# Moving the member counts' inverse from GpSimd to VectorE in a fused four-layer graph network

## The chip, the cores and the metric

The kernel runs on one NeuronCore of a Trainium2 chip. The metric is the device time of one execution in microseconds (us). The kernel before takes 1412.4 us (median of 3 runs, 1411.93 to 1412.66). Below, PE is TensorE, DVE is VectorE, ACT is ScalarE, POOL is GpSimd, and SP is the engine whose queue issues all DMAs. Lines written L592 are lines of the kernel before.

## The reference

128 independent graphs, each with 128 nodes and 256 features, pass through four residual layers. Cut to what matters:

```python
h = relu(layernorm(x)); x = x + L0(h, adj)     # hypergraph convolution 256->512, relu, layernorm, 512->256
h = relu(layernorm(x)); x = x + L1(h, adj)     # normalised graph convolution, tanh
h = relu(layernorm(x)); x = x + L2(h, adj)     # pairwise scores, tanh, leaky, exp, weighted sum
h = relu(layernorm(x)); x = x + L3(h, adj)     # three graph convolutions

# inside L0's hypergraph_conv:
H  = (adj != 0)
xw = einsum('ncd,hd->nch', x, W)
Dn = einsum('nce,ne->nc', H, w);  Dn = where(Dn > 0, 1 / Dn, 0)
Be = H.sum(axis=1);               Be = where(Be > 0, 1 / Be, 0)
out = Dn * (H @ (Be * (H^T @ xw))) + b
```

`Be`, one over the number of members of each hyperedge, is what the change is about. Every node has an edge to itself, so each count is at least 1.

## The kernel before, in words

Graphs go through the core in 16 groups of 8. A group is four streams, A to D, of two graphs each (J = 2), so a tile such as `RES_A` holds 128 nodes by two graphs by 256 features, and a tile such as `ST_A[:, BE, :]` holds one number per node and graph, 128 by 2. In all there are 64 passages of a stream.

The same steps are done for each stream, and the streams are a quarter of a period apart. What each engine does in which order is a table of slots: `DVE_SLOTS`, `POOL_SLOTS` and so on give each step a nominal time in a period of 88, stream number i is put 22 i later, and `ordered` sorts the whole. A slot beyond 88 is done one group later. Nothing else orders an engine's work: it takes its steps strictly in that order, and each step waits on semaphores for what it reads. The slots of one engine are not on the clock of another. `run` writes the first group out, then a loop over groups 1 to 15 whose waits compare with registers, then the leftovers.

The front of a stream works like this. DVE's `T` (L562) turns the adjacency into 0 and 1 (`HT`) and accumulates the counts `CNT`. POOL's `TB` (`members_share`, L748) adds a tiny number and raises to the power -1, which gives `BE`. ACT's `B` (L424) scales `HT` by `BE` into `BHT`, PE's `G` (L311) multiplies `HT` and `BHT`, ACT copies the result (L432), and DVE's `DA` to `DD` (L569 to L587) take the degrees from it. Meanwhile DVE's `X` and `XA` (L551, L559) take mean and variance of the input, POOL's `N0` (L726 to L738) makes scale and shift, and ACT's `H0` (L414) applies them.

Every feature product is made in three passes (L366 and L373): ACT copies a PSUM bank rounded into `UHI` (L445), DVE subtracts to get the rest `ULO` (L592), and PE multiplies `UHI` with both parts of the weight and then `ULO` with the high part (L373). So each product ends in a short chain PE, ACT, DVE, PE. The steps named `2W`, `3W`, `5W` below are such products.

In the attention layer DVE's `3L` (L648, the leaky step, both operands the same SBUF tile `AE`) is followed by ACT's exponential (L480), by DVE's sums `3R` (L660) and by `3E` (L654). POOL adds residuals with operations over 512 numbers per node: `RX` (L764), `RB` (L770), `X3` (L789), and `2A` (L780, twice 256).

The setup of the constant weights hangs on steps of the first stream: `run` takes a table from (stream, step) to a function that is called behind that step in the first group. `first_weights` (L504) scales ones by columns, makes `W2G`, and splits the first weight (L501). It waits for DMAs of the weights and for ACT's rounding.

Of the kernel before, what the change touches and what calls it, by code (L numbers as in the profile page):

```python
# [9 lines left out]
P = 128  # L10
J = 2
STREAMS = ("A", "B", "C", "D")
LN_EPS = 1e-5
TINY = 1.1754944e-38
# [12 lines left out]
DVE_SLOTS = {  # L27
# [5 lines left out]
POOL_SLOTS = {  # L33
    "TB": 22.80, "N0": 23.21, "DI": 32.53, "RX": 35.58, "RB": 43.38, "NZ": 46.54, "RH": 50.72, "AT": 51.59, "N1": 53.29,
    "2A": 68.84, "N2": 70.77, "2S": 75.24, "N3": 94.85, "X3": 99.95}
# [14 lines left out]
PE_ORDER, ACT_ORDER, DVE_ORDER, POOL_ORDER, SP_ORDER = map(ordered, (PE_SLOTS, ACT_SLOTS, DVE_SLOTS, POOL_SLOTS, SP_SLOTS))  # L50


def program(nc, xs, adj_t, adj_r, w1t, w2t, l1w, l2w, l2wt, l3w1, l3w2, l3w3, cols, b1, b2, l1b, l3b1, l3b2, l3b3, out):
# [6 lines left out]
    with ExitStack() as ctx:  # L60
        def sb(name, shape, dt=F32):
            return ctx.enter_context(nc.sbuf_tensor(name, shape, dt))
# [4 lines left out]
        def sem(name, s=""):  # L67
            key = f"{name}_{s}" if name in PER_STREAM else name
            if key not in sems:
                sems[key] = ctx.enter_context(nc.semaphore(key))  # L70
            return sems[key]
# [21 lines left out]
        JUNK = sb("JUNK", [P, J, P])  # L93
        MONE, MHALF, SMALL, EPS = (sb(n, [P, J if n != "SMALL" else 2 * J]) for n in ("MONE", "MHALF", "SMALL", "EPS"))
        EIGHTH, LEAST = SMALL[:, 0:J], SMALL[:, J:2 * J]

# [401 lines left out]
        def _(dve):  # L498
# [45 lines left out]
            def stats(src, tag, ready=None):  # L544
                def f(s, c, k):
                    if ready is None:
                        dve.wait_ge(sem("x_loaded", s), c["dma"])
                    for j in range(J):
                        if ready is not None:
                            dve.wait_ge(sem(ready), c["v"][j])  # L550
                        last = nc.vector.bn_stats(BN[s][:, j, :], src[s][:, j, :])  # L551
                    last.then_inc(sem("bn" + tag), 1)
                return f

            def aggregate(tag):
                def f(s, c, k):
                    dve.wait_ge(sem("bn" + tag), c["n1"])
                    for j in range(J):
                        nc.vector.bn_aggr(MV[s][:, j, :], BN[s][:, j, :]).then_inc(sem("mv" + tag), 2)  # L559
                return f  # L560

            def members(s, c, k):  # L562
# [4 lines left out]
                last.then_inc(sem("ht_ready"), 1)  # L567

            def degrees(s, c, k):  # L569
                dve.wait_ge(sem("diagonal_loaded", s), c["dma"])  # L570
                dve.wait_ge(sem("cG"), c["n1"])
                nc.vector.tensor_scalar(ST[s][:, DNM, :], DNS[s], TINY, None, ALU.max).then_inc(sem("dnm"), 1)
                nc.vector.scalar_tensor_tensor(ST[s][:, DG1, :], DIAG[s][:, :], 0.0, DGH[s], ALU.is_equal, ALU.add)\
                    .then_inc(sem("deg_ready"), 1)
# [106 lines left out]
            def last_out(s, c, k):  # L681
# [4 lines left out]

            parts = {"X": stats(X, "0"), "XA": aggregate("0"), "T": members, 
                     "DA": degrees, "DB": degrees_inverse, "DC": degrees_positive, "DD": shift_scale, "0W": hidden,
# [5 lines left out]
            dve.wait_ge(sem("ones_ready"), 1)  # L694
            run(dve, DVE_ORDER, parts, {("A", "XA"): first_weights, ("A", "0U"): centred_weights, ("A", "0S"): last_weights})

        @block.gpsimd
        def _(pool):
            for s in STREAMS:
                nc.gpsimd.memset(BHT[s][:, :, P + 1], 1.0)  # L700
            nc.gpsimd.memset(ONES[:, :], 1.0).then_inc(sem("ones_ready"), 1)
            nc.gpsimd.memset(EIGHTH, 0.125)
            nc.gpsimd.memset(EPS[:, :], LN_EPS)
# [3 lines left out]
            nc.gpsimd.memset(MONE[:, :], -1.0)  # L707
            nc.gpsimd.memset(LEAST, TINY)
            nc.gpsimd.memset(MHALF[:, :], -0.5).then_inc(sem("mhalf_ready"), 1)
# [37 lines left out]

            def members_share(s, c, k):  # L748

                pool.wait_ge(sem("ht_ready"), c["n1"])  # L750
                nc.gpsimd.tensor_tensor(ST[s][:, CNM, :], ST[s][:, CNT, :], LEAST, ALU.add).then_inc(sem("cnm"), 1)
                pool.wait_ge(sem("cnm"), c["n1"])
                nc.gpsimd.tensor_tensor(ST[s][:, BE, :], ST[s][:, CNM, :], MONE[:, :], ALU.pow).then_inc(sem("be_ready"), 1)

            def gcn_degrees(s, c, k):
# [27 lines left out]
            def node_scores(s, c, k):  # L783
                pool.wait_ge(sem("s_ready"), c["n1"])
                nc.gpsimd.tensor_tensor(ST[s][:, S8, :], ST[s][:, SC, :], EIGHTH, ALU.mult).then_inc(sem("s8_ready"), 1)

            def last_bias(s, c, k):
                pool.wait_ge(sem("h3_ready"), c["v"][J - 1])
                nc.gpsimd.tensor_tensor(RES[s][:, :, :], RES[s][:, :, :], pair(L3B3[:, :]), ALU.add).then_inc(sem("x3b_ready"), 1)  # L789

            parts = {"N0": norm("0"), "TB": members_share, "AT": with_loops, "DI": gcn_degrees, "RX": rest_x, "RB": rest_b2, "RH": rest_h,
                     "NZ": norm("z"), "N1": norm("1", DINV), "2A": gcn_add, "N2": norm("2"), "2S": node_scores, "N3": norm("3"),
# [43 lines left out]
```

## Time and profile before

| | |
|---|---|
| median of 3 runs | 1412.4 us |
| the profiled execution | 1411.93 us, of it a span of 1410.1 us |
| granted TensorE clock, mean | 0.995 of full speed |
| busy, share of the span | PE 97%, PE weight loads 94%, DVE 87%, ACT 70%, POOL 71% |
| busiest parts of the chain that ended last | PE lines L366 37%, L331 24%, L373 19% |

The shares are averages over three stages. In the first 70 us the pipeline fills, one stream behind another; then comes the long regular part; in the last 70 us it drains. Idle time of an engine costs something only where PE waits for it in the end. Times in timelines are counted from the start of the span. An "idle before" in brackets names what ended the wait. A line of the timeline marked x2 is two instructions together.

### The profile page before, as it was taken

What the parts mean: (1) busy time and instruction counts of PE and PEld (TensorE: products, weight loads), DVE (VectorE), ACT (ScalarE), POOL (GpSimd) and SP (SyncE); (2) the same over time, 40 slices, a digit from 0 to 9 for tenths busy, and PEclk for the clock granted to TensorE, in tenths of its full rate; (3) what the DMA queues carried; (4) which work ended last, traced back from release to release, by engine and by line L of the source; (5) the groups of instructions that cost most, each with busy time, mean ns of one, the idle gap of its engine ahead of it and who ended that gap; (6) DMA issues with size and microseconds to landing.
All of it is one profiled execution on the core that took longest, in us unless ns stands there. A gap on an engine that the chain in (4) does not pass through costs nothing.

```text
span 1410.1 us, 34586 instructions
## 1 busy us (share of the span) xinstructions
PE 1373.2 (97%) x10900; PEld 1324.9 (94%) x10900; DVE 1227.0 (87%) x3873; ACT 981.3 (70%) x2312; POOL 997.7 (71%) x2005
## 2 busy tenths in 40 slices
PE   4899999999999999999999999999999999999997
PEld 3799999999999999999999999999999999999996
DVE  5788898898898898898898898898898898898884
ACT  3577777777776777777776777776777777777763
POOL 3677777777777777777777777777777777777751
PEclk8999999999999999999999999999999999999999
DMA  6011121111111111111111111111111111111100
GB/s 190 2 42 36 46 52 34 44 52 34 45 52 34 45 52 34 45 52 33 45 52 32 46 52 31 47 52 31 47 52 30 48 52 29 49 52 31 33 20 23
DMA packets 83079, 62.70 MB, mean 44 GB/s; under 512 B 40304, under 2 KB 65520, under 8 KB 83056
## 3 DMA queue, kind: packets, MB, share of 16 engines
q1 hardware_dynamic: 83056, 62.43, 16.2%
q8 instruction: 11, 0.18, 0.1%
q14 instruction: 12, 0.10, 0.0%
HBM read 45.62 MB, written 16.78 MB: 44 GB/s over the span
## 4 chain that ended last, share of the span: by engine, by line
PE 95%; DVE 2%; POOL 1%; ACT 1%; issue 0%; DMA 0%; SPq 0%; DVEq 0%; POOLq 0%
PE BANK L366 29%; PE BANK L331 24%; PE BANK L373 15%; PE WIDE L366 8%; PE WIDE L342 8%; PE WIDE L373 4%; PE BANK L358 2%; PE BANK L316 2%; PE BANK L385 2%; DMA W<-in_w1t 0%; PE WIDE L279 0%; DVE BN_A L551 0%; POOL LN_A L730 0%; DVE WLO1W L501 0%; DVE BN_C L551 0%
## 5 line engine op out<-in xcount | busy, mean ns | idle before, releaser
L445 ACT ACTIVATE UHI_B<-BANK 128x512 fp32r<-128x512 f32 x96 | 57.2, 596 | 44.8 <-PE BANK L331 44.8
L592 DVE TENSOR_TENSOR ULO_D<-BANK,UHI_D 128x512 fp32r<-128x512 f32 x96 | 66.0, 687 | 24.3 <-ACT UHI_D L445 23.6
L445 ACT ACTIVATE UHI_C<-BANK 128x512 fp32r<-128x512 f32 x96 | 57.2, 596 | 42.1 <-PE BANK L331 42.1
L445 ACT ACTIVATE UHI_D<-BANK 128x512 fp32r<-128x512 f32 x96 | 57.2, 596 | 40.9 <-PE BANK L331 40.9
L445 ACT ACTIVATE UHI_A<-BANK 128x512 fp32r<-128x512 f32 x96 | 57.2, 596 | 40.2 <-PE BANK L331 40.2
L592 DVE TENSOR_TENSOR ULO_C<-BANK,UHI_C 128x512 fp32r<-128x512 f32 x96 | 65.9, 687 | 19.4 <-ACT UHI_C L445 18.7
L592 DVE TENSOR_TENSOR ULO_A<-BANK,UHI_A 128x512 fp32r<-128x512 f32 x96 | 66.0, 687 | 16.1 <-ACT UHI_A L445 15.7
L592 DVE TENSOR_TENSOR ULO_B<-BANK,UHI_B 128x512 fp32r<-128x512 f32 x96 | 65.9, 687 | 14.6 <-ACT UHI_B L445 13.9
L480 ACT ACTIVATE BANK<-BANK 128x256 f32<-128x256 f32 x64 | 23.6, 368 | 63.5 <-DVE BANK L648 63.5
L726 POOL TENSOR_TENSOR LN_D<-MV_D,EPS 128x2 f32<-128x2 f32 x80 | 15.6, 195 | 63.7 <-DVE MV_D L559 63.7
L726 POOL TENSOR_TENSOR LN_A<-MV_A,EPS 128x2 f32<-128x2 f32 x80 | 15.7, 196 | 60.4 <-DVE MV_A L559 60.4
L730 POOL TENSOR_TENSOR LN_B<-LN_B,MHALF 128x2 f32<-128x2 f32 x80 | 55.8, 698 | 1.3
L730 POOL TENSOR_TENSOR LN_A<-LN_A,MHALF 128x2 f32<-128x2 f32 x80 | 55.7, 696 | 1.3
L730 POOL TENSOR_TENSOR LN_C<-LN_C,MHALF 128x2 f32<-128x2 f32 x80 | 55.7, 696 | 1.3
L730 POOL TENSOR_TENSOR LN_D<-LN_D,MHALF 128x2 f32<-128x2 f32 x80 | 55.7, 696 | 1.3
L331 PE MATMUL BANK<-T_D,H_D 128*128 128x128 f32 x384 | 52.0, 278 | 1.6 <-ACT H_D L485 1.4
L414 ACT ACTIVATE H_A<-RES_A,LN_A 128x256 f32<-128x256 f32 x96 | 52.0, 591 | 2.0 <-POOL LN_A L738 2.0
L414 ACT ACTIVATE H_D<-RES_D,LN_D 128x256 f32<-128x256 f32 x96 | 52.1, 592 | 1.9 <-POOL LN_D L738 1.9
L331 PE MATMUL BANK<-T_C,H_C 128*128 128x128 f32 x384 | 51.9, 278 | 0.9 <-ACT H_C L485 0.7
L726 POOL TENSOR_TENSOR LN_B<-MV_B,EPS 128x2 f32<-128x2 f32 x80 | 15.8, 198 | 52.1 <-DVE MV_B L559 52.1
L414 ACT ACTIVATE H_C<-RES_C,LN_C 128x256 f32<-128x256 f32 x96 | 52.0, 591 | 0.9 <-POOL LN_C L738 0.9
L414 ACT ACTIVATE H_B<-RES_B,LN_B 128x256 f32<-128x256 f32 x96 | 52.1, 592 | 0.5 <-POOL LN_B L738 0.5
(501 smaller groups left out, 5940.7 us busy)
## 6 DMA issues: line engine op xcount, KB each, us to landing
X_A<-in_xs SPq DMA_DIRECT2D x16, 256.0 KB, 2.9
X_B<-in_xs SPq DMA_DIRECT2D x16, 256.0 KB, 2.8
X_C<-in_xs SPq DMA_DIRECT2D x16, 256.0 KB, 2.8
X_D<-in_xs SPq DMA_DIRECT2D x16, 256.0 KB, 2.9
out_rows<-O_A SPq DMA_DIRECT2D x16, 256.0 KB, 2.0
out_rows<-O_B SPq DMA_DIRECT2D x16, 256.0 KB, 2.1
out_rows<-O_C SPq DMA_DIRECT2D x16, 256.0 KB, 2.1
out_rows<-O_D SPq DMA_DIRECT2D x16, 256.0 KB, 2.1
```

The lines of the kernel that those rows point to most:

```text
L316: last = nc.tensor.matmul(bank(s, "G")[:, j * (P + 2):(j + 1) * (P + 2)], HT[s][:, j, :], BHT[s][:, j, :], start=True, stop=True)
L331: last = nc.tensor.matmul(bank(s, step)[:, at:at + P], lhs[s][:, j, m * P:(m + 1) * P], rhs(s, j), start=True, stop=True)
L342: last = nc.tensor.matmul(bank(s, "1U")[:, j, m * P:(m + 1) * P], Z[s][:, j, m * P:(m + 1) * P], GZ[s][:, j, :], start=True, stop=True)
L358: nc.tensor.matmul(to[:, :], SHARES[:, :], BIAS[step][:, :, :], start=True, stop=False)
L366: nc.tensor.matmul(dst, UHI[s][:, at[m]:at[m] + P], w[:, m, :], start=(w is lo and m == 0 and not biased), stop=False)
L373: last = nc.tensor.matmul(dst, ULO[s][:, at[m]:at[m] + P], hi[:, m, :], start=False, stop=(m == chunks - 1 and (j == J - 1 or not biased)))
L385: last = nc.tensor.matmul(bank(s, "3S")[:, j * P:(j + 1) * P], part[s][:, j:j + 1].to_broadcast([P, P]), IDENTR[:, :], start=(part is SHI) ...
L414: nc.scalar.activation(dst[s][:, j, :], src[s][:, j, :], ACT.Relu, bias=LN[s][:, NB, j:j + 1], scale=LN[s][:, RSTD, j:j + 1]).then_inc(sem ...
L445: nc.scalar.activation(UHI[s][:, 0:J * D], bank(s, step)[:, :], ACT.Copy).then_inc(sem(f"c{step}"), 1)
L592: nc.vector.tensor_tensor(ULO[s][:, 0:J * D], bank(s, step)[:, :], UHI[s][:, 0:J * D].bitcast(F32), ALU.subtract).then_inc(sem(f"l{step}"), 1)
L726: nc.gpsimd.tensor_tensor(ve, MV[s][:, :, 1], EPS[:, :], ALU.add).then_inc(sem("ve" + tag), 1)
L730: nc.gpsimd.tensor_tensor(rstd, ve, MHALF[:, :], ALU.pow)\
```

## The change

The power on POOL is taken out, and two small DVE instructions, a maximum with 1.0 (`TC`) and a reciprocal (`TB`), are put in. The constant tile `LEAST` goes. The call of `first_weights` moves with the names: it now hangs behind `("A", "TB")`, where it hung behind `("A", "XA")`.

```diff
 DVE_SLOTS = {
-    "T": 1.35, "X": 1.84, "XA": 3.92, "DA": 7.12, ...
+    "T": 1.35, "X": 1.84, "TC": 2.52, "TB": 3.72, "XA": 3.92, "DA": 7.12, ...
 POOL_SLOTS = {
-    "TB": 22.80, "N0": 23.21, ...
+    "N0": 23.21, ...
...
+            def members_some(s, c, k):
+                dve.wait_ge(sem("ht_ready"), c["n1"])
+                nc.vector.tensor_scalar(ST[s][:, CNM, :], ST[s][:, CNT, :], 1.0, None, ALU.max).then_inc(sem("cnm"), 1)
+
+            def members_share(s, c, k):
+                dve.wait_ge(sem("cnm"), c["n1"])
+                nc.vector.reciprocal(ST[s][:, BE, :], ST[s][:, CNM, :]).then_inc(sem("be_ready"), 1)
...
-            run(dve, DVE_ORDER, parts, {("A", "XA"): first_weights, ("A", "0U"): centred_weights, ("A", "0S"): last_weights})
+            run(dve, DVE_ORDER, parts, {("A", "TB"): first_weights, ("A", "0U"): centred_weights, ("A", "0S"): last_weights})
...
-            nc.gpsimd.memset(LEAST, TINY)
...
-            def members_share(s, c, k):
-
-                pool.wait_ge(sem("ht_ready"), c["n1"])
-                nc.gpsimd.tensor_tensor(ST[s][:, CNM, :], ST[s][:, CNT, :], LEAST, ALU.add).then_inc(sem("cnm"), 1)
-                pool.wait_ge(sem("cnm"), c["n1"])
-                nc.gpsimd.tensor_tensor(ST[s][:, BE, :], ST[s][:, CNM, :], MONE[:, :], ALU.pow).then_inc(sem("be_ready"), 1)
```

The other changed lines only rename the constant `EIGHTH`.

**DVE, the very first instructions.** Before (`MV_A` is the mean and variance of stream A's input, `SPREAD`, `W2G` and `WLO0W` are `first_weights`):

```order
L565 TENSOR_SCALAR HT_A,ST_A<-TF_A 128x128 x2
L551 BN_STATS BN_A<-X_A 128x6 x2
L559 BN_AGGR MV_A<-BN_A 128x2 x2
L507 TENSOR_SCALAR SPREAD<-ONES,COLS 128x128 x4
L509 TENSOR_SCALAR SPREAD<-ONES,COLS 128x128 x2
L512 CAST IDENTR<-IDENT 128x128
L515 TENSOR_SCALAR W2G<-W,COLS 128x256 x4
L501 TENSOR_TENSOR WLO0W<-W,WHI0W 128x1024
L572 TENSOR_SCALAR ST_A<-G_A 128x2
```

In the changed kernel (its lines have other numbers):

```order
L564 TENSOR_SCALAR HT_A,ST_A<-TF_A 128x128 x2
L550 BN_STATS BN_A<-X_A 128x6 x2
L570 TENSOR_SCALAR ST_A<-ST_A 128x2
L574 RECIPROCAL ST_A<-ST_A 128x2
L506 TENSOR_SCALAR SPREAD<-ONES,COLS 128x128 x4
L508 TENSOR_SCALAR SPREAD<-ONES,COLS 128x128 x2
L511 CAST IDENTR<-IDENT 128x128
L514 TENSOR_SCALAR W2G<-W,COLS 128x256 x4
L500 TENSOR_TENSOR WLO0W<-W,WHI0W 128x1024
L558 BN_AGGR MV_A<-BN_A 128x2 x2
L579 TENSOR_SCALAR ST_A<-G_A 128x2
```

The aggregate of stream A's statistics now stands behind all of `first_weights`.

**DVE, around the front of stream D, in the first group** (in the loop it is the same, with instructions that count registers between). The neighbours belong to stream A's attention (`Z_A` are the sums of L660, `AE_A` is L654) and to stream C's first product (`Z_C`). Before:

```order
L648 SCALAR_TENSOR_TENSOR BANK<-AE_A 128x256
L565 TENSOR_SCALAR HT_D,ST_D<-TF_D 128x128 x2
L551 BN_STATS BN_D<-X_D 128x6 x2
L660 SCALAR_TENSOR_TENSOR Z_A,ST_A<-BANK,R_A 128x128 x2
L654 TENSOR_TENSOR AE_A<-BANK,T_A 128x256
L608 SCALAR_TENSOR_TENSOR Z_C<-WIDE,ST_C,B 128x512 x2
L559 BN_AGGR MV_D<-BN_D 128x2 x2
L592 TENSOR_TENSOR ULO_B<-BANK,UHI_B 128x512
```

In the changed kernel:

```order
L655 SCALAR_TENSOR_TENSOR BANK<-AE_A 128x256
L564 TENSOR_SCALAR HT_D,ST_D<-TF_D 128x128 x2
L550 BN_STATS BN_D<-X_D 128x6 x2
L667 SCALAR_TENSOR_TENSOR Z_A,ST_A<-BANK,R_A 128x128 x2
L570 TENSOR_SCALAR ST_D<-ST_D 128x2
L661 TENSOR_TENSOR AE_A<-BANK,T_A 128x256
L615 SCALAR_TENSOR_TENSOR Z_C<-WIDE,ST_C,B 128x512 x2
L574 RECIPROCAL ST_D<-ST_D 128x2
L558 BN_AGGR MV_D<-BN_D 128x2 x2
L599 TENSOR_TENSOR ULO_B<-BANK,UHI_B 128x512
```

The maximum stands between the sums and `AE_A`, the reciprocal between `Z_C` and the aggregate. The same holds for the other streams with the names turned.

**POOL, first group, between stream B's residual and stream C's layer norm.** Before (`SMALL` holds the tiny constant, `MONE` the exponent -1):

```order
L764 TENSOR_TENSOR RES_B<-TMP_B,X_B 128x512
L770 TENSOR_TENSOR RES_B<-RES_B,B 128x512
L751 TENSOR_TENSOR ST_C<-ST_C,SMALL 128x2
L753 TENSOR_TENSOR ST_C<-ST_C,MONE 128x2
L726 TENSOR_TENSOR LN_C<-MV_C,EPS 128x2
L728 TENSOR_TENSOR LN_C<-MV_C,MONE 128x2
```

In the changed kernel:

```order
L763 TENSOR_TENSOR RES_B<-TMP_B,X_B 128x512
L769 TENSOR_TENSOR RES_B<-RES_B,B 128x512
L732 TENSOR_TENSOR LN_C<-MV_C,EPS 128x2
L734 TENSOR_TENSOR LN_C<-MV_C,MONE 128x2
L736 TENSOR_TENSOR LN_C<-LN_C,MHALF 128x2
```

The two instructions between the residual and the layer norm's scale are gone. PE, ACT and SP keep their order.

## Rows read from the trace of the kernel before

**Rows 1.** Busy time by stretch: us of each engine, PEclk, DMA share, GB/s.

```profile
33.00:38.00 5.00, 4.54 (x21) 4.54 (x22) 0.78 (x2) 2.01 (x5) 2.60 (x3) 0.50 0.00 0
50.00:68.00 18.00, 14.72 (x102) 12.74 (x101) 15.49 (x50) 13.08 (x34) 14.46 (x29) 1.00 0.00 0
88.00:1320.00 1232.00, 1232.00 (x9902) 1195.21 (x9902) 1105.49 (x3498) 884.94 (x2095) 903.66 (x1806) 1.00 0.16 43
```

**Rows 2.** Timeline of the start: start, duration, engine, line, tiles, idle before.

```profile
4.88 0.25 DVE L559 BATCH_NORM_AGGREGATE MV_A<-BN_A 128x2 f32<-128x6 f32 x2
6.28 0.20 POOL L738 TENSOR_TENSOR LN_A<-LN_A 128x2 f32<-128x2 f32 x1
...
10.33 1.08 ACT L414 ACTIVATE H_A<-X_A,LN_A 128x256 f32<-128x256 f32 x2
11.06 2.05 PE L331 MATMUL BANK<-G_A,H_A 128*128 128x128 f32 x8 [1.05 <-ACT H_A L414]
11.21 0.17 DVE L572 TENSOR_SCALAR ST_A<-G_A 128x2 f32<-128x2 f32 x1
```

**Rows 3.** Timeline, PE's first hidden product.

```profile
33.46 3.78 PE L342 MATMUL WIDE<-GZ_A,Z_A 128*128 128x128 f32 x16 [4.04 <-ACT GZ_A L461]
```

**Rows 4.** Timeline of the fill, POOL and what follows it on ACT.

```profile
47.77 0.19 POOL L751 TENSOR_TENSOR ST_C<-ST_C,SMALL 128x2 f32<-128x2 f32 x1
48.05 0.70 POOL L753 TENSOR_TENSOR ST_C<-ST_C,MONE 128x2 f32<-128x2 f32 x1
...
54.46 1.09 ACT L414 ACTIVATE H_A<-RES_A,LN_A 128x256 f32<-128x256 f32 x2 [0.39 <-POOL LN_A L738]
```

**Rows 5.** Timeline, small DVE instructions and POOL's running at the same time.

```profile
50.97 0.63 DVE L572 TENSOR_SCALAR ST_C<-G_C 128x2 f32<-128x2 f32 x1 [0.83 <-ACT G_C L432]
...
59.79 0.43 DVE L648 SCALAR_TENSOR_TENSOR BANK<-AE_A 128x256 f32<-128x256 f32 x1
...
728.17 0.73 POOL L743 TENSOR_TENSOR AT_B<-HT_B,OFFDIAG 128x256 f32<-128x256 f32 x1
728.20 0.73 DVE L638 CAST SHI_A<-ST_A 128x2 fp32r<-128x2 f32 x1
```

**Rows 6.** Timeline of one stream's place in the regular part.

```profile
733.29 1.29 POOL L789 TENSOR_TENSOR RES_D<-RES_D,L3B 128x512 f32<-128x512 f32 x1
...
733.39 1.48 DVE L648 SCALAR_TENSOR_TENSOR BANK<-AE_A 128x256 f32<-128x256 f32 x1
...
736.25 1.29 POOL L764 TENSOR_TENSOR RES_C<-TMP_C,X_C 128x512 f32<-128x512 f32 x1 [1.67 <-ACT TMP_C L439]
736.27 0.41 DVE L654 TENSOR_TENSOR AE_A<-BANK,T_A 128x256 f32<-128x256 f32 x1
...
738.53 0.69 DVE L592 TENSOR_TENSOR ULO_B<-BANK,UHI_B 128x512 fp32r<-128x512 f32 x1 [0.37 <-ACT UHI_B L445]
...
740.02 0.39 PE L373 MATMUL BANK<-WHI2W,ULO_B 128*128 128x256 f32 x2
...
740.33 0.68 DVE L592 TENSOR_TENSOR ULO_D<-BANK,UHI_D 128x512 fp32r<-128x512 f32 x1
...
741.63 0.40 PE L373 MATMUL BANK<-WHI5W,ULO_D 128*128 128x256 f32 x2
...
742.21 1.43 POOL L780 TENSOR_TENSOR RES_B<-RES_B,TMP_B 128x256 f32<-128x256 f32 x2
...
743.71 0.17 DVE L572 TENSOR_SCALAR ST_D<-G_D 128x2 f32<-128x2 f32 x1 [1.04 <-ACT G_D L432]
743.79 0.15 DVE L573 SCALAR_TENSOR_TENSOR ST_D<-DIAG_D,G_D 128x2 f32<-128x2 f32 x1
```

**Rows 7.** Timeline of the fill around stream D's front and PE's last wait.

```profile
61.59 1.29 POOL L764 TENSOR_TENSOR RES_C<-TMP_C,X_C 128x512 f32<-128x512 f32 x1
...
63.84 0.69 DVE L592 TENSOR_TENSOR ULO_B<-BANK,UHI_B 128x512 fp32r<-128x512 f32 x1 [0.34 <-ACT UHI_B L445]
...
67.58 0.48 PE L366 MATMUL BANK<-WLO3W,UHI_A 128*128 128x256 f32 x2 [0.83 <-DVE ULO_A L592]
```

More of the change, by code:

```diff
@@ L33 @@
 POOL_SLOTS = {
-    "TB": 22.80, "N0": 23.21, "DI": 32.53, "RX": 35.58, "RB": 43.38, "NZ": 46.54, "RH": 50.72, "AT": 51.59, "N1": 53.29,
+    "N0": 23.21, "DI": 32.53, "RX": 35.58, "RB": 43.38, "NZ": 46.54, "RH": 50.72, "AT": 51.59, "N1": 53.29,
     "2A": 68.84, "N2": 70.77, "2S": 75.24, "N3": 94.85, "X3": 99.95}
@@ L93, in program @@
         JUNK = sb("JUNK", [P, J, P])
-        MONE, MHALF, SMALL, EPS = (sb(n, [P, J if n != "SMALL" else 2 * J]) for n in ("MONE", "MHALF", "SMALL", "EPS"))
-        EIGHTH, LEAST = SMALL[:, 0:J], SMALL[:, J:2 * J]
+        MONE, MHALF, EIGHTH, EPS = (sb(n, [P, J]) for n in ("MONE", "MHALF", "EIGHTH", "EPS"))
         def per_stream(name, *shape, dt=F32):
@@ L685, in last_out @@
                 nc.vector.tensor_tensor(O[s][:, :, :], bank(s, "6W")[:, :], RES[s][:, :, :], ALU.add).then_inc(sem("c6W"), 1)
-            parts = {"X": stats(X, "0"), "XA": aggregate("0"), "T": members,
+            parts = {"X": stats(X, "0"), "XA": aggregate("0"), "T": members, "TC": members_some, "TB": members_share,
                      "DA": degrees, "DB": degrees_inverse, "DC": degrees_positive, "DD": shift_scale, "0W": hidden,
@@ L701, in _ @@
             nc.gpsimd.memset(ONES[:, :], 1.0).then_inc(sem("ones_ready"), 1)
-            nc.gpsimd.memset(EIGHTH, 0.125)
+            nc.gpsimd.memset(EIGHTH[:, :], 0.125)
             nc.gpsimd.memset(EPS[:, :], LN_EPS)
@@ L784, in node_scores @@
                 pool.wait_ge(sem("s_ready"), c["n1"])
-                nc.gpsimd.tensor_tensor(ST[s][:, S8, :], ST[s][:, SC, :], EIGHTH, ALU.mult).then_inc(sem("s8_ready"), 1)
+                nc.gpsimd.tensor_tensor(ST[s][:, S8, :], ST[s][:, SC, :], EIGHTH[:, :], ALU.mult).then_inc(sem("s8_ready"), 1)
             def last_bias(s, c, k):
@@ L789, in last_bias @@
                 nc.gpsimd.tensor_tensor(RES[s][:, :, :], RES[s][:, :, :], pair(L3B3[:, :]), ALU.add).then_inc(sem("x3b_ready"), 1)
-            parts = {"N0": norm("0"), "TB": members_share, "AT": with_loops, "DI": gcn_degrees, "RX": rest_x, "RB": rest_b2, "RH": rest_h,
+            parts = {"N0": norm("0"), "AT": with_loops, "DI": gcn_degrees, "RX": rest_x, "RB": rest_b2, "RH": rest_h,
                      "NZ": norm("z"), "N1": norm("1", DINV), "2A": gcn_add, "N2": norm("2"), "2S": node_scores, "N3": norm("3"),
```

2 rows, old and new, of the table DVE_SLOTS are left out of this document.

## The prediction

> **What bounds the kernel now.** I read the busy time by stretch first, then the timeline where PE waits, then one stream's place in the regular part. From 88 to 1320 us PE is busy for all 1232 us, at the full clock, while DVE is busy 1105 and POOL 904 [rows 1]. So here PE sets the time, and POOL, the engine that is relieved, has 27% to spare. PE waits only in the fill and the drain: between 50 and 68 us it is busy 14.7 of 18 us [rows 1], and its last wait of the fill ends at 67.58 [rows 7]. Whatever happens up to there shifts the end by what it shifts that point. Whatever happens behind it counts only if it makes PE wait where it did not. That second kind is multiplied by up to 64 stream passages, so I look at DVE's timeline, not at sums.
>
> **Removed on POOL.** Each passage loses an addition and a power: 47.77 to 48.75, so 1.0 us [rows 4]. In the regular part POOL waits 1.67 us for ACT ahead of the residual [rows 6], and PE never waits: worth nothing. In the fill it is worth something at one place. POOL runs without a pause from the residuals of B over these two to the residual of A, and ACT then waits 0.39 us for it at 54.46 [rows 4]. If POOL comes up to 1.0 us earlier, I take that wait away, as ACT's own work ends there: -0.39.
>
> **The setup, moved with the names.** Before, stream A's statistics are aggregated at 4.88, POOL's last step on them starts at 6.28 and ends at 6.48, and ACT normalises from 10.33, PE starting on it at 11.06 after a wait of 1.05 [rows 2]. Now the aggregate stands behind all of `first_weights`. That setup waits for its own weight DMAs, and the instruction that followed it before started at 11.21 [rows 2]. The aggregate takes that place, POOL's chain of 1.60 us (4.88 to 6.48) ends at 12.81, ACT starts at about 12.84 instead of 10.33, and PE at 13.57: +2.51. Does it reach 67.58? PE runs its setup products in order behind this one, DVE waits for them and then splits the remaining weights and aggregates A's hidden statistics without a pause, and PE's next work of A, at 33.46, waits 4.04 us for that [rows 3]. I see no slack on that chain. Bounds: 0, if something else held 33.46, to 2.51. I take 2.51.
>
> PE's clock can move this. It is at 1.2 GHz (0.50) from 33 to 38 [rows 1], after PE's pause. The pause ahead of the first product grows from 1.05 to 3.56 us, and the rise may come sooner or later behind either start. If the 3.78 us of matmuls from 33.46 [rows 3] ran at 2.4 GHz, 1.9 would be saved, and as much more at the low level would cost 1.9. I take 0 and keep -1.9 and +1.9 for the range.
>
> **Added on DVE.** Two instructions of 128x2 per passage. An instruction of the same kind, the maximum of L572, is followed after 0.08 us and takes 0.17 [rows 6]. At 0.08 each the pair is 0.16. In the start it comes once on the chain, in stream B: +0.16. In the regular part it stands ahead of a wait of 0.37 for ACT [rows 6], which hides it.
>
> But the maximum has a second price. The same L572 took 0.63 at 50.97, and the equally small cast of L638 0.73, ending with a POOL operation that had started 0.03 us before it (728.17, 728.20) [rows 5]. The leaky step L648 takes 0.43 alone [rows 5] and 1.48 where a POOL operation started 0.10 before it and ended at 734.58 [rows 6]. So such a DVE instruction stands still until a running POOL operation ends. The new maximum falls exactly on such a start. It follows the sums, so it can begin at 736.27 at the earliest, where `AE_A` now begins. POOL's 1.29 us residual begins at 736.25 [rows 6]. Both times hang on the end of L648, so the distance is the same for each stream. Lower bound 0.08, upper bound the whole residual. I take held: until 737.54, and what follows on DVE is late by 1.2.
>
> What is late next: `AE_A`, then `Z_C`, then the rest `ULO_B`. The wait of 0.37 takes part of it, so with both instructions `ULO_B` is late by 1.2 + 0.16 - 0.37, about 0.95, and starts at about 739.45. It ends at 740.14. PE starts on a rest about 0.14 after it ends, so at 740.28 instead of 740.02: 0.26 of waiting. `ULO_D`, 0.92 late, ends at 740.33 + 0.92 + 0.68 = 741.93, and PE reaches it at 742.07 instead of 741.63 [rows 6]: 0.45 in all for this passage. At 743.71 DVE waits 1.04 for ACT [rows 6], which takes up the rest.
>
> Does it recur each time? In a delayed passage POOL's L780, from 742.21 [rows 6], is late by about 0.9, so L572 behind it meets it, as at 50.97. DVE stays some 0.3 behind PE, and POOL's next chain too. Then the POOL operation at 733.29 comes 0.3 later, while the leaky step at 733.39 is brought back by DVE's waits. Their distance is only 0.10 [rows 6], so now the leaky step comes first and takes 0.43 instead of 1.48. DVE is 1 us ahead, and that passage has no wait. The next one starts level again. So I expect every second passage to pay: 59 passages (all but the first five) by 0.45 by one half = 13.3.
>
> The Trainium skill, in "SBUF — State Buffer", section "Who interferes with whom", says that DVE and GpSimd share a pair of ports under an exclusive lock, that a `tensor_scalar` can take it, and that issue order decides who blocks. By issue order a maximum that came first would pass and cost nothing, which is the third rival below. The trace agrees with the lock in its 0.63 and 1.48.
>
> In the fill the same meets stream D's front: POOL's residual at 61.59 covers the maximum (near 61.6), `ULO_B` at 63.84 had waited only 0.34 [rows 7], so it is late by 1.2 + 0.16 - 0.34, about 1.0. Up to PE's last wait at 67.58, which is for DVE, nothing gives it back: +0.95.
>
> **Sum.** -0.39 + 2.51 + 0.16 + 0.95 + 13.3 = 16.5. The profiled execution took 1411.93 (span 1410.1 and 1.8 around it), which is 0.5 under the median. That gives 1428.4 against the profile and 1428.9 against the median; I say 1428.9.
>
> **The rivals.** A change under 0.2% (2.8 us) can't be told from none here.
>
> First, no passage recovers: the leaky step is never first, each of the 59 pays 0.45. 3.2 + 26.6 = 29.8, so 1442. For it: DVE is busy 90% of the regular part, so small delays lose their cover. Against: the distance of 0.10 is small.
>
> Second, on the other side, not slower: the maximum is held, yet POOL's relief pays more than the setup costs. It decides if the clock rises one stretch sooner at 33.46 (-1.9) and both waits at 54.46 and 58 shrink (-1.0 for the whole of POOL's 1.0 us instead of 0.39), while the regular part hides the hold: 2.51 + 0.16 - 1.9 - 1.0 = -0.2, so 1412.2, and faster only if the setup's shift is partly absorbed. For it: POOL is on the chain in the fill. Against: PE has no idle time to give back behind 67.58.
>
> Third, the maximum gets in ahead of the residual, 0.02 us away, or the hold is covered. Then DVE pays 0.16 under a wait of 0.37, and only the setup is left: 2.51 + 0.16 - 0.39 = 2.3, so 1414.7. For it: 0.02 us is less than start times can be trusted. Against: the cast was held at 0.03, each time.
>
> **How the numbers follow.** Forecast 0.48; no recovery 0.20; maximum first or hold covered 0.26; relief wins 0.06. The third case is within 0.2% mostly, but with the clock's +1.9 it passes 2.8 us in a fourth of it. Slower: 0.48 + 0.20 + 0.07 = 0.75. Same: 0.19 of the third and 0.02 of the last: 0.21. Faster: 0.04. The range reaches from the lower part of the third case, 1414.0, to just short of the no-recovery case, 1441.0, leaving some 0.2 outside. For the forecast alone 1421 to 1436, as a third or all but a fifth of the passages pay.
>
> **What the profile after would show.** The maximum's mean: about 1.3 us if held, 0.17 if not. PE's busy time short of the stretch between 90 and 1300, with waits named after DVE at the L373 of `2W` and `5W`, if the hold reaches it. The leaky step alternating between 0.43 and 1.48 if passages recover. Stream A's aggregate near 11.2, ACT's first normalise near 12.8. A's hidden product near 36 instead of 33.46. The forecast is wrong if the maximum stays at 0.17, or if it is held and PE still never waits.

## The result, and the profile after

The changed kernel takes 1437.3 us (median of 4 runs, 1436.98 to 1437.62) against 1412.2 for the kernel before on the same chip (4 runs, 1411.75 to 1412.66). The ratio is taken over all 21 executions of the changed kernel (1434.15 to 1437.62, median 1435.6). It is 1.0166, with a 95% interval of 1.0153 to 1.0178: slower by 23 us or so. The four alone would give 25.2. The prediction was 1428.9, with a range from 1414.0 to 1441.0. The profiled execution took 1435.79 us, with a span of 1433.8 and a clock of 0.995, as before.

Busy time of the whole span of the changed kernel, from the head of its page:

```profile
PE 1392.3 (97%) x10900; PEld 1331.7 (93%) x10900; DVE 1287.9 (90%) x4001; ACT 990.5 (69%) x2312; POOL 947.7 (66%) x1876
```

Busy time by stretch, same kernel, same columns as [rows 1]:

```profile
33.00:42.00 9.00, 4.80 (x22) 4.80 (x23) 4.12 (x13) 2.27 (x5) 3.53 (x5) 0.50 0.00 0
50.00:68.00 18.00, 14.66 (x102) 12.65 (x100) 15.51 (x54) 12.49 (x31) 13.59 (x26) 1.00 0.01 2
90.00:1340.00 1250.00, 1250.00 (x9890) 1200.67 (x9889) 1162.39 (x3609) 893.06 (x2094) 857.66 (x1685) 1.00 0.15 43
```

PE is still busy for every microsecond of the regular part, at the full clock. Yet it gets through fewer matmuls: 9890 in 1250 us, 7.91 per us, where [rows 1] have 9902 in 1232, 8.04 per us. The same work takes longer, and the profile counts it as busy.

The start, to be read against [rows 2, 3]. Timeline: start, duration, engine, line, tiles, and in brackets the idle time before and what ended it:

```profile
4.72 0.15 DVE L570 TENSOR_SCALAR ST_A<-ST_A 128x2 f32<-128x2 f32 x1
...
10.28 1.14 DVE L514 TENSOR_SCALAR W2G<-W,COLS 128x256 f32<-128x256 f32 x4 [2.05 <-DMA TMP_D<-in_l2wt]
11.33 1.22 DVE L500 TENSOR_TENSOR WLO0W<-W,WHI0W 128x1024 fp32r<-128x1024 f32 x1
12.47 0.24 DVE L558 BATCH_NORM_AGGREGATE MV_A<-BN_A 128x2 f32<-128x6 f32 x2
14.20 1.09 ACT L413 ACTIVATE H_A<-X_A,LN_A 128x256 f32<-128x256 f32 x2 [4.15 <-POOL LN_A L744]
...
37.20 3.78 PE L341 MATMUL WIDE<-GZ_A,Z_A 128*128 128x128 f32 x16 [5.12 <-ACT GZ_A L460]
```

The aggregate of A stands behind the setup, as the order said. It comes at 12.47 and not at 11.21, since the setup itself is late: DVE waits 2.05 for the weight DMA. Before, it waited 0.41 at the same place:

```profile
9.03 1.14 DVE L515 TENSOR_SCALAR W2G<-W,COLS 128x256 f32<-128x256 f32 x4 [0.41 <-DMA TMP_D<-in_l2wt]
```

The product of [rows 3] starts at 37.20, which is 3.74 later.

One passage of the regular part. The maximum is L570, the leaky step L655, the rests `ULO` L599, PE's feature products L365 and L372, its product `G` L315; L788, L763, L769 and L779 are POOL's X3, RX, RB and 2A:

```profile
596.96 1.29 POOL L788 TENSOR_TENSOR RES_A<-RES_A,L3B 128x512 f32<-128x512 f32 x1
597.07 1.48 DVE L655 SCALAR_TENSOR_TENSOR BANK<-AE_B 128x256 f32<-128x256 f32 x1
...
599.93 1.28 POOL L763 TENSOR_TENSOR RES_D<-TMP_D,X_D 128x512 f32<-128x512 f32 x1 [1.67 <-ACT TMP_D L438]
599.95 1.29 DVE L570 TENSOR_SCALAR ST_A<-ST_A 128x2 f32<-128x2 f32 x1
601.15 0.41 DVE L661 TENSOR_TENSOR AE_B<-BANK,T_B 128x256 f32<-128x256 f32 x1
...
603.02 0.65 DVE L599 TENSOR_TENSOR ULO_C<-BANK,UHI_C 128x512 fp32r<-128x512 f32 x1
603.72 0.50 PE L372 MATMUL BANK<-WHI2W,ULO_C 128*128 128x256 f32 x2
604.78 0.67 DVE L599 TENSOR_TENSOR ULO_A<-BANK,UHI_A 128x512 fp32r<-128x512 f32 x1
605.51 0.50 PE L372 MATMUL BANK<-WHI5W,ULO_A 128*128 128x256 f32 x2
606.29 0.67 DVE L599 TENSOR_TENSOR ULO_B<-BANK,UHI_B 128x512 fp32r<-128x512 f32 x1
606.56 0.61 PE L315 MATMUL BANK<-BHT_A,HT_A 128*128 128x130 f32 x4
607.11 0.47 PE L365 MATMUL BANK<-WLO3W,UHI_B 128*128 128x256 f32 x2
```

The maximum starts 0.02 us behind POOL's residual and lasts as long as it, 1.29 us. The reader can follow the delay down: `AE_B` starts 1.20 later than where it would have followed the sums, the rests have no wait for ACT left ahead of them, and the first two rests are used (L372) by pairs of matmuls that last 0.50 where [rows 6] have 0.39 and 0.40. The first rest starts 5.95 behind the leaky step; in [rows 6] it is 5.14, so it is 0.8 late. No idle time stands ahead of any of these matmuls. A short wait inside a product shows as a longer matmul, and as matmuls that come further apart: 3W starts 0.55 behind the start of L315. Before, it was 0.37:

```profile
742.57 0.61 PE L316 MATMUL BANK<-BHT_D,HT_D 128*128 128x130 f32 x4
742.94 0.49 PE L366 MATMUL BANK<-WLO3W,UHI_A 128*128 128x256 f32 x2
```

The first matmul of 3W does not read the rest. But it writes the PSUM bank that DVE subtracts `ULO_B` from, and so it has to wait until that subtraction is done. It follows 0.15 behind its end, at 606.96.

The leaky step and POOL's X3 in the passages around it. In every fourth the leaky step comes first:

```profile
575.94 0.42 DVE L655 SCALAR_TENSOR_TENSOR BANK<-AE_A 128x256 f32<-128x256 f32 x1
576.01 1.50 POOL L788 TENSOR_TENSOR RES_D<-RES_D,L3B 128x512 f32<-128x512 f32 x1
...
618.61 1.29 POOL L788 TENSOR_TENSOR RES_B<-RES_B,L3B 128x512 f32<-128x512 f32 x1
618.71 1.48 DVE L655 SCALAR_TENSOR_TENSOR BANK<-AE_C 128x256 f32<-128x256 f32 x1
640.26 1.29 POOL L788 TENSOR_TENSOR RES_C<-RES_C,L3B 128x512 f32<-128x512 f32 x1
640.36 1.48 DVE L655 SCALAR_TENSOR_TENSOR BANK<-AE_D 128x256 f32<-128x256 f32 x1
661.89 0.42 DVE L655 SCALAR_TENSOR_TENSOR BANK<-AE_A 128x256 f32<-128x256 f32 x1
661.96 1.50 POOL L788 TENSOR_TENSOR RES_D<-RES_D,L3B 128x512 f32<-128x512 f32 x1
```

It is the passage of stream A each time. DVE's lines between 100 and 1340 us, with count, sum, mean ns and idle time before:

```profile
L655 DVE SCALAR_TENSOR_TENSOR BANK<-AE_C 128x256 f32<-128x256 f32 x15 | 22.9, 1527 | 0.0
...
L570 DVE TENSOR_SCALAR ST_C<-ST_C 128x2 f32<-128x2 f32 x15 | 19.4, 1291 | 0.0
...
L655 DVE SCALAR_TENSOR_TENSOR BANK<-AE_A 128x256 f32<-128x256 f32 x14 | 5.9, 423 | 0.0
```

**Where the time went.** The distance from one leaky step to the next is the length of a passage, and I use it below as the measure of every kernel. There are 59 such distances between the third leaky step and the 62nd. Before, they add up to 1248.6 us, 21.16 each. After, to 1268.1: 15 short ones of 21.14 and 44 long ones of 21.61. That is +19.5: 44 times 0.45, less 0.3 by which the short ones are below 21.16. Up to the second leaky step (81.33, before at 77.34) the changed kernel has lost 4.0, and behind the 62nd 0.2. The three make up the 23.7 us by which the spans differ.

### The profile page after: what moved, and what is told of

Read it like the earlier page. It is cut to its first block, busy times and chain, and to the rows that moved or that the text cites. A ratio compares the mean times of both kernels' runs of the same rounds, so it can differ in the third digit from the quotient of the medians.

```text
span 1433.8 us, 34585 instructions
## 1 busy us (share of the span) xinstructions
PE 1392.3 (97%) x10900; PEld 1331.7 (93%) x10900; DVE 1287.9 (90%) x4001; ACT 990.5 (69%) x2312; POOL 947.7 (66%) x1876
## 4 chain that ended last, share of the span: by engine, by line
PE 95%; DVE 2%; ACT 1%; issue 0%; DMA 0%; POOL 0%; SPq 0%; DVEq 0%; POOLq 0%
PE BANK L365 29%; PE BANK L330 24%; PE BANK L372 15%; PE WIDE L365 8%; PE WIDE L341 8%; PE WIDE L372 4%; PE BANK L357 2%; PE BANK L315 2%; PE BANK L384 2%; DMA TMP_D<-in_l2wt 0%; PE WIDE L278 0%; DVE BN_B L550 0%; DVE BN_C L550 0%; ACT UHI_D L444 0%; PE WIDE L284 0%
## 5 line engine op out<-in xcount | busy, mean ns | idle before, releaser
L599 DVE TENSOR_TENSOR ULO_D<-BANK,UHI_D 128x512 fp32r<-128x512 f32 x96 | 65.2, 680 | 18.7 <-ACT UHI_D L444 18.0
L599 DVE TENSOR_TENSOR ULO_A<-BANK,UHI_A 128x512 fp32r<-128x512 f32 x96 | 65.2, 680 | 12.3 <-ACT UHI_A L444 11.8
L599 DVE TENSOR_TENSOR ULO_C<-BANK,UHI_C 128x512 fp32r<-128x512 f32 x96 | 65.1, 678 | 11.1 <-ACT UHI_C L444 9.3
L599 DVE TENSOR_TENSOR ULO_B<-BANK,UHI_B 128x512 fp32r<-128x512 f32 x96 | 65.7, 684 | 10.4 <-ACT UHI_B L444 8.5
L732 POOL TENSOR_TENSOR LN_C<-MV_C,EPS 128x2 f32<-128x2 f32 x80 | 15.8, 197 | 77.7 <-DVE MV_C L558 77.7
```

Source lines behind the costliest of these rows:

```text
L599: nc.vector.tensor_tensor(ULO[s][:, 0:J * D], bank(s, step)[:, :], UHI[s][:, 0:J * D].bitcast(F32), ALU.subtract).then_inc(sem(f"l{step}"), 1)
L732: nc.gpsimd.tensor_tensor(ve, MV[s][:, :, 1], EPS[:, :], ALU.add).then_inc(sem("ve" + tag), 1)
```

## Experiments

Ratios are to the kernel before, run beside each on the same chip, with their 95% intervals.

### Is it the maximum that costs the regular part?

**The maximum ahead of the sums.** Only its slot is changed, so that it comes about 0.4 us ahead of POOL's residual.

```diff
-    "T": 1.35, "X": 1.84, "TC": 2.52, "TB": 3.72, ...
+    "T": 1.35, "X": 1.84, "TC": 2.00, "TB": 3.72, ...
```

> The changed kernel with the maximum's slot 2.00 instead of 2.52, so that it stands ahead of the sums and about 0.4 us ahead of POOL's residual. Same work on each engine. Theory (only the hold behind the residual costs in the regular part): the maximum takes 0.1 to 0.2 us, passages are 21.16 us apart again, and the time is 1412.2 + 3.7 - 0.5 (POOL's relief in the fill) = 1415.4. Rival (DVE's load does it, 64 times two more instructions at 90% busy): still above 1430.

Measured: 1416.3 us, ratio 1.0023 (1.0013 to 1.0033). One passage of it, DVE and POOL:

```profile
612.21 0.14 DVE L570 TENSOR_SCALAR ST_B<-ST_B 128x2 f32<-128x2 f32 x1
...
612.61 1.29 POOL L763 TENSOR_TENSOR RES_A<-TMP_A,X_A 128x512 f32<-128x512 f32 x1 [1.68 <-ACT TMP_A L438]
```

The same instruction, 0.40 us ahead of the residual, takes 0.14 us. The loss of the regular part is gone: the passages are 21.18.

This kernel shows one thing more. The maximum is not held here, and still the leaky step comes first at stream A in 6 of the 15 groups of the regular part. In the other 9 the two start within 0.01. One of the six:

```profile
652.05 0.42 DVE L655 SCALAR_TENSOR_TENSOR BANK<-AE_A 128x256 f32<-128x256 f32 x1
652.06 1.57 POOL L788 TENSOR_TENSOR RES_D<-RES_D,L3B 128x512 f32<-128x512 f32 x1
```

**No maximum at all.** Every count is at least 1, so the reciprocal can be taken of the counts themselves.

```diff
-                nc.vector.tensor_scalar(ST[s][:, CNM, :], ST[s][:, CNT, :], 1.0, None, ALU.max).then_inc(sem("cnm"), 1)
...
-                nc.vector.reciprocal(ST[s][:, BE, :], ST[s][:, CNM, :]).then_inc(sem("be_ready"), 1)
+                nc.vector.reciprocal(ST[s][:, BE, :], ST[s][:, CNT, :]).then_inc(sem("be_ready"), 1)
```

> The changed kernel without the maximum: the reciprocal is taken of the counts themselves, which are all at least 1. Theory: the reciprocal is not held (0.15 us), so as with the maximum moved, 1415.4. Rival (any small DVE instruction at this place costs): above 1425, half of the loss.

Measured: 1416.5, ratio 1.0023 (1.0014 to 1.0033), passages of 21.18. A maximum that isn't held is as cheap as none. At 0.40 us ahead the maximum has ended before the residual starts, so the two never overlap. The leaky step and X3 do overlap, in either order: 0.10 behind, the leaky step takes 1.48; 0.07 ahead (575.94 above), it takes 0.42 and X3 grows from 1.29 to 1.50. This agrees with the Trainium skill, "SBUF — State Buffer", section "Who interferes with whom", which says that issue order decides which of the two blocks.

### What is the setup worth?

**The setup moved, on the kernel before.** `first_weights` is hung behind `("A", "X")`, which puts it ahead of A's aggregate as the change does.

```diff
-            run(dve, DVE_ORDER, parts, {("A", "XA"): first_weights, ...
+            run(dve, DVE_ORDER, parts, {("A", "X"): first_weights, ...
```

> The kernel before, with first_weights hooked behind X, and nothing else: no work moves between engines. Theory: 1412.2 + 3.7 = 1415.9. Rival (the shift is hidden behind 67 us): 1412.

Measured: 1416.4, ratio 1.0023 (1.0014 to 1.0032). Its hidden product:

```profile
36.55 3.78 PE L342 MATMUL WIDE<-GZ_A,Z_A 128*128 128x128 f32 x16 [4.05 <-ACT GZ_A L461]
```

It comes 3.09 later than in [rows 3], and the kernel takes 3.3 longer (2.0 to 4.5 by the interval): a shift of the fill passes on to the end about one for one. Not closer than that: between 50 and 68 us the granted clock of this profile is 0.91, where both the kernel before and the changed one have 1.00, and PE's product of stream B there takes 2.88 for 2.05.

**The setup put back, on the changed kernel.**

```diff
-            run(dve, DVE_ORDER, parts, {("A", "TB"): first_weights, ...
+            run(dve, DVE_ORDER, parts, {("A", "XA"): first_weights, ...
```

> The changed kernel, with first_weights hooked behind XA again. Theory (the setup's shift and the hold are separate terms that add up): about 1433.6, 3.7 us under the changed kernel's 1437.3, since A's hidden product came 3.74 us later in the profile (33.46 to 37.20). Its maximum still takes about 1.3 us in the regular part. Rival (the fill's shift only sets the phases of the regular part and is taken up there): within 1 us of 1437.

Measured: 1434.9 (1432.7 to 1437.5 in 5 runs), ratio 1.0157 (1.0143 to 1.0170). The product starts at 33.84, and the passages are those of the change, 15 short and 44 long, 1268.1 in sum. So the hold costs 22 us by itself. Putting the setup back should have gained 3.7. The profiled spans differ by 3.1 (1430.7, 1433.8), but the ratios only by 0.0009, some 1.3 us, with intervals that overlap. The two parts, 21.8 and 3.3, add up to 25.1, and the change costs 23.4 by its ratio. That they simply add is in keeping with the intervals and not shown more closely.

**Both out: no maximum, setup back.** The two edits together. What is left of the change is POOL's relief and the reciprocal.

> The changed kernel without the maximum and with first_weights behind XA. Theory: only POOL's relief in the fill is left, 0.3 to 0.5 us under before. Rival (POOL's relief pays in the regular part too): more than 2 us under before.

Measured: 1411.6, ratio 0.9999 (0.9990 to 1.0008). POOL is busy 943.6 us of this span against 997.7 before, and the time is that of before. Its relief is worth nothing that can be measured, which by the interval is less than 1.4 us.

### Does the hold cost because DVE has no slack there?

**POOL's X3 behind the residual.** The changed kernel with X3 at 103.00 instead of 99.95. POOL then does it right after the residual RX and not ahead of it, so nothing holds the leaky step. The maximum is still held.

```diff
-    "2A": 68.84, "N2": 70.77, "2S": 75.24, "N3": 94.85, "X3": 99.95}
+    "2A": 68.84, "N2": 70.77, "2S": 75.24, "N3": 94.85, "X3": 103.00}
```

> The changed kernel with POOL's slot X3 103.00 instead of 99.95: the operation that holds the leaky step (L789 of before) now stands behind the residual. Theory (the loss is what DVE can't cover): the leaky step takes 0.43 in each passage, the maximum is still held for about 1.3, but DVE is 1.05 us earlier, so passages are 21.16 apart and the time is 3 us over before. Rival (a hold costs PE whatever stands ahead of it): 20 us or more over before.

Measured: 1415.4, ratio 1.0026 (1.0016 to 1.0036), passages of 21.18. One of them:

```profile
588.01 0.42 DVE L655 SCALAR_TENSOR_TENSOR BANK<-AE_B 128x256 f32<-128x256 f32 x1
...
589.81 1.29 POOL L763 TENSOR_TENSOR RES_D<-TMP_D,X_D 128x512 f32<-128x512 f32 x1 [1.87 <-ACT TMP_D L438]
589.82 1.30 DVE L570 TENSOR_SCALAR ST_A<-ST_A 128x2 f32<-128x2 f32 x1
591.06 1.28 POOL L788 TENSOR_TENSOR RES_A<-RES_A,L3B 128x512 f32<-128x512 f32 x1
```

The maximum is held as long as ever, 1.30 us, and costs nothing, because the leaky step gives back 1.06 (0.42 for 1.48). It is not the held instruction that costs 22 us but the second hold within 3 us on an engine that had 0.37 to spare.

**The same with the setup back.**

> The changed kernel with POOL's bias residual X3 at slot 103.00 (so the leaky step is not held and DVE has 1 us of slack) and first_weights hung behind (A, XA) again. The maximum is still held for 1.2 to 1.3 us. If the two losses of the change are just the uncovered hold and the setup, this takes what the kernel before takes, 1412 (the X3 kernel alone took 1415.4 and the setup 3.3 of it): 1411.5 to 1413. If POOL's relief is worth anything it would show here as less than 1411.

Measured: 1412.8, ratio 0.9994 (0.9985 to 1.0003), passages of 21.17. Both losses are undone with the maximum still held, and again there is no gain from POOL's relief.

### The parts alone on the kernel before, and a surprise

Here nothing reads the result of the added instruction, POOL keeps its own pair, and the setup stays.

**A maximum added.**

```diff
+        SCRATCH = sb("SCRATCH", [P, J])
         MONE, MHALF, SMALL, EPS = (sb(n, ...
...
-    "T": 1.35, "X": 1.84, "XA": 3.92, ...
+    "T": 1.35, "X": 1.84, "TC": 2.52, "XA": 3.92, ...
...
+                nc.vector.tensor_scalar(SCRATCH[:, :], ST[s][:, CNT, :], 1.0, None, ALU.max)
```

> The kernel before with a maximum of the counts into a scratch tile added on DVE at slot 2.52; nothing reads it, POOL keeps its power, the setup stays. Theory (the hold alone makes the regular part's loss): 1.3 us for the added instruction, about 44 of 59 passages longer by 0.5, so 21 us more than before plus up to 1 in the fill. Rival (taking the two POOL instructions out shifts the phases and is needed for the loss): under 5 us more than before.

Measured: 1441.7, ratio 1.0212 (1.0196 to 1.0227), passages of 21.65. That is 29.7 us and not the 21 to 22 expected.

**A reciprocal added in the same place**, by the same edit:

```diff
+                nc.vector.reciprocal(SCRATCH[:, :], ST[s][:, CNT, :])
```

> The kernel before with a reciprocal of the counts into a scratch tile added at the same place. Theory: 0.15 us, not held, and the same time as before within 0.5 us. Rival (a small DVE instruction costs whatever it is): more than 5 us over before.

Measured: 1420.9, ratio 1.0066 (1.0051 to 1.0082), where no change was expected. One passage, DVE and POOL:

```profile
740.57 1.29 POOL L769 TENSOR_TENSOR RES_C<-TMP_C,X_C 128x512 f32<-128x512 f32 x1 [1.67 <-ACT TMP_C L440]
...
740.59 0.15 DVE L572 RECIPROCAL SCRATCH<-ST_D 128x2 f32<-128x2 f32 x1
740.66 0.40 DVE L659 TENSOR_TENSOR AE_A<-BANK,T_A 128x256 f32<-128x256 f32 x1
```

The reciprocal starts 0.02 behind the residual, exactly where the maximum is held, and takes 0.15 us; `AE_A` follows at once. But each passage takes 21.30, and PE falls behind bit by bit, at products that wait for nobody. The instruction gives no reason for that. The tile might: `SCRATCH` stands ahead of most others. In the built program it moves every tile allocated behind it by 32 bytes (`UHI_A` from byte 131264 to 131296). The change itself moves none: it has the same addresses as the kernel before.

**The tile alone, which nothing touches.**

```diff
+        SCRATCH = sb("SCRATCH", [P, J])
         MONE, MHALF, SMALL, EPS = (sb(n, ...
```

> The kernel before with the 8-byte tile SCRATCH allocated where the two kernels with an added maximum and an added reciprocal had it (just ahead of MONE), which no instruction touches. If the 9 us of the added reciprocal came from the tile, whose allocation moves every later tile (UHI, ULO, Z, H and the rest), this kernel takes about 1421, the leaky steps come every 21.30 us and the 256-column matmuls of 3W last 282 ns in the mean. If they came from the reciprocal itself, it takes 1412, with 21.16 us and 276 ns. Between the two, in proportion, if both have a share.

Measured: 1421.7, ratio 1.0054 (1.0039 to 1.0070), passages of 21.31. Matmuls by form between 100 and 1340 us: count, sum, mean ns. Before, then with the tile:

```profile
L331 PE MATMUL BANK<-T_C,H_C 128*128 128x128 f32 x360 | 48.5, 278 | 0.0
L358 PE MATMUL BANK<-BIAS5W,SHARES 128*128 128x512 f32 x59 | 23.2, 392 | 0.0
L373 PE MATMUL BANK<-WHI3W,ULO_C 128*128 128x256 f32 x60 | 11.7, 276 | 0.0
```

```profile
L332 PE MATMUL BANK<-T_C,H_C 128*128 128x128 f32 x360 | 48.5, 278 | 0.0
L359 PE MATMUL BANK<-BIAS5W,SHARES 128*128 128x512 f32 x58 | 23.1, 398 | 0.0
L374 PE MATMUL BANK<-WHI3W,ULO_C 128*128 128x256 f32 x60 | 12.0, 280 | 0.0
```

An unused tile of 8 bytes makes the kernel 8 us slower. The 128-column products keep their 278 ns. The bias products over 512 columns take 4 to 5 ns more in the mean of all streams, the 256-column ones of 2W and 3W 1 to 5, and the 512-column ones of 0W 2 to 4. 1W's don't change, and 5W's are quicker by up to 3. Over a passage these differences add up to about 0.12 us, most of the 0.15 that it is longer.

**The reciprocal with its tile last**, behind every other allocation:

> The kernel before with the reciprocal added in the same place, its SCRATCH allocated behind every other tile, so that no tile that a matmul reads is moved. If the tile was the cause, 1412 to 1413 (DVE's 0.08 per passage is hidden), leaky steps every 21.16 to 21.18 us. If the instruction was the cause, 1421 again.

Measured: 1412.8, ratio 0.9992 (0.9983 to 1.0001), passages of 21.17. The reciprocal is free, and the 9 us were the tile's: by itself it costs 7.9, and the two intervals (1.0051 to 1.0082, 1.0039 to 1.0070) overlap.

**The maximum with its tile last:**

> The kernel before with the maximum added at its new place (held 1.2 to 1.3 us), SCRATCH allocated behind every other tile. It was 1441.7 with the tile ahead of MONE, 21.65 us in each passage. If the tile's part is simply added, 1433 and about 21.50 us per passage. If the hold sets the passage by itself, 21.65 stays and with it 1441: then the loss of the change (three passages of four at 21.65) owes the fourth to what POOL no longer does. If passages recover as in the change, 1433 as well, but with a pattern of 21.65 and 21.15 and a leaky step of 0.42 in the short ones.

Measured: 1435.7, ratio 1.0154 (1.0139 to 1.0170), DVE's lines between 100 and 1340 us:

```profile
L653 DVE SCALAR_TENSOR_TENSOR BANK<-AE_C 128x256 f32<-128x256 f32 x15 | 22.9, 1526 | 0.0
...
L572 DVE TENSOR_SCALAR SCRATCH<-ST_C 128x2 f32<-128x2 f32 x15 | 19.3, 1288 | 0.0
```

The tile's part (1.0054) and this (1.0154) add up to 1.0208, inside the interval of the first version (1.0212). And this is the ratio of the changed kernel with its setup back, 1.0157. So the held maximum alone makes the regular part's loss, whatever POOL does with its 1.0 us.

One thing here is not as in the change. No passage has its leaky step first: all 59 are long, 21.45 to 21.67, 21.56 in the mean and 1272.1 in sum, 4.0 more than with POOL relieved (1268.1, in its profiled execution). It looks as if POOL's relief has a part in the recovery of every fourth passage. It is not enough by itself: in the two kernels that have the relief and no maximum the leaky step never gets ahead in the regular part. But the ratios of this kernel and of the change with its setup back don't differ by more than their intervals, and the kernel with the setup back spreads over 4.7 us from run to run, so I leave the 4 us as seen in one profile each, and not as shown.

## Why the prediction was right, and where it was off

**POOL's relief, −0.39.** It is small, as said. The wait of 0.39 at ACT's normalise [rows 4] is gone, and the first leaky step is late by 3.23 (63.02 for 59.79) where the product of [rows 3] is late by 3.74, so about 0.5 came back in the fill. In one profile each the size is rough: with the relief alone (no maximum, setup back) it was 0.18. Behind the fill nothing came back.

**The setup, +2.51.** Right in its chain, too small in its size: 3.74 at the product. It took the row of before that stood behind the setup as the place of the aggregate. But in this run the setup's own DMA landed 1.25 later (W2G at 10.28, before at 9.03), about as much as the term fell short. That is not all there is to it. With the maximum first and with none, W2G started at 8.99 and 9.05 and the aggregate came where the prediction had it (11.18, 11.24), and yet the product started at 36.41 and 36.58, 3.0 and 3.1 late. With X3 moved, the aggregate came at 11.13 and the product at 35.71, only 2.25 late. And in the kernels that leave the setup where it was, the product starts anywhere from 32.87 to 34.31. So the term of 2.51 lies within what the profiles scatter by, what the setup waits for isn't a constant, and how the 3.74 divides isn't settled. The clock neither gave nor took at the product: 0.50 in that stretch before and after, and the matmuls 3.78 in both.

**The hold.** Held by the whole residual, at a distance of 0.01 to 0.03, wherever it comes behind the residual's start in the regular part, but for one time among some 350 in these profiles. That one is in the changed kernel with its setup back:

```profile
574.38 1.34 POOL L763 TENSOR_TENSOR RES_C<-TMP_C,X_C 128x512 f32<-128x512 f32 x1 [0.23 <-ACT TMP_C L438]
574.39 0.17 DVE L570 TENSOR_SCALAR ST_D<-ST_D 128x2 f32<-128x2 f32 x1
```

So at 0.01 the order can still fall either way.

PE was to wait 0.45 in such a passage, and the long passages measure 21.61 against 21.16. The size is right but its make-up isn't, and that they agree is in part luck. The rest was to be late by 1.2 + 0.16 - 0.37, which is 0.99 and not the "about 0.95" written, and the working then went on with 0.92, so that 0.99 would have given some 0.5. It was late by 0.8, in part because the 1.2 already holds the maximum's own 0.08.

The working had two waits, 0.26 at 2W and 0.19 at 5W, and took all to be over there. By the starts of PE's products against the leaky step, in the mean of the 44 long passages, there are three, of about 0.18, 0.15 and 0.20. The third is at 3W, whose bank is freed by the third rest in the same row of DVE work. The wait of 1.04 for ACT [rows 6] comes only behind that one. They make 0.53, of which 0.08 comes back by the end of the passage; where that comes from I haven't settled.

One row was misread, too. The leaky step's 0.43 at 59.79 is not "alone" but beside a POOL operation of 128x2 that ran from 59.74 for 0.70 and did not hold it.

**The recovery, one half: the term that was mis-sized, and its cause was wrong.** The effect on the passage is as told. Where the leaky step gets ahead of X3, it takes 0.42 and not 1.48, and that passage pays nothing. But it does so only for stream A, once in each group of four: 44 of the 59 passages pay and not 29 or 30. 44 times 0.45 is 19.8, where the prediction had 13.3. That is the bulk of what it fell short by. In spans the change cost 23.7 where the sum had 16.5, so 7.2 more: 6.2 here (19.5 for 13.3), 1.2 from the setup, and less than 0.3 from the smaller terms together. The median of the four runs beside it, 1437.3, is 8.4 above the forecast and not 7.2, since it lies 1.5 above the profiled execution where the median before lay 0.5 above.

The step that failed was "their distance is only 0.10, so now the leaky step comes first". In the trace a passage that has paid is followed by one in which the leaky step stands behind X3 by 0.09 to 0.11, as in the kernel before, or by 0.02 to 0.04: DVE and POOL are set back by nearly the same amount, and their order isn't turned.

At stream A it is turned in every group, by 0.25 down to less than 0.01. What turns it is not that a passage has paid: with the maximum ahead of the sums no passage pays, and at stream A the leaky step is first in 6 of 15 groups and even with X3 in the others, while at B, C and D it stays 0.10 behind. It is not POOL's relief or the hold by itself either: with the relief and no maximum it stays 0.10 behind at A as well, and with the maximum held and POOL not relieved it is never first. So the payment and the relief of a turned passage were right, the chain from one to the other was not, and a forecast inside its range owes something to luck. Why stream A, I haven't settled. Each engine's list starts anew once a group near that place, and the few hundredths that it takes may come from there, but no run tried it.

**Stream D's front, +0.95.** From the first to the second leaky step the passage grew from 17.55 to 18.31: +0.76. In the profiles of the five other kernels that hold the maximum it is 18.26 to 18.36, in the rest 17.52 to 17.57.

**What the profile after was to show.** The maximum's mean, the two values of the leaky step and the late start came as said, the start at 12.47 and 14.20 rather than 11.2 and 12.8. "PE's busy time short of the stretch, with waits named after DVE" did not: PE shows 1250 of 1250. By its last sentence the prediction would have called itself wrong on this sign, held and PE never waiting. PE does wait, but inside its products, where busy time doesn't show it. A's hidden product was to come near 36 and came at 37.20.

**The rivals.** That no passage recovers would have given 1442. Three of four paid, which lies halfway between that rival and the forecast. That the relief wins is out: two kernels that keep it without the losses are at 0.9999 and 0.9994. That the maximum gets in first did not happen in the change, and is what happens with the maximum ahead of the sums, at 1.0023.

## What to carry to other kernels

Before a small instruction is put on VectorE, look at what GpSimd starts in the same tenth of a microsecond. A 128x2 `tensor_scalar` costs 0.14 us or 1.29, and a slot a few instructions earlier, or a form that isn't held (here the reciprocal alone), is the cure. When two such holds fall within one stretch of a busy engine, it is enough to remove either. And when an experiment adds a tile, put it behind all others: otherwise it measures the addresses as well.

## What the runs showed of the hardware that was not expected

- Tiles moved by 32 bytes, with no instruction changed, slow some products over 256 and 512 columns by up to about 2% (276 to 280 ns, 392 to 398 ns in the rows shown), leave others alone and quicken a few, and make the kernel 0.54% slower (0.39 to 0.70%). The Trainium skill, "SBUF — State Buffer", section "Operand start alignment", says that a float32 operand may start at any multiple of 4 bytes. Both addresses are such, and both work; the run shows that their speed differs. Which of the moved operands matters was not tried.
- A reciprocal of 128x2 that starts 0.02 us behind a POOL residual takes 0.15 us, where a maximum of the same size at the same distance takes 1.29.
- Waits of 0.15 to 0.2 us in PE's products leave no idle time in the records. They are found by counting matmuls per stretch, or by comparing the distances between a fixed instruction and PE's starts in both traces.
